# Moving reads, converts and loads in the order of the engines' programs, in an attention and expert kernel

## The edit

In step 2 the pieces `v0` and `k1` trade places, and with them their banks: `k1` is now in bank 1 and `v0` in bank 2. ScalarE's program has one pair of exponentials ahead of `hi_o` in step 0, `hi_ctx` and the read of `q1` ahead of `hi_o` in step 1, and the read of `k1` ahead of `hi_o` in step 2. VectorE does `lo_o` and `stats1` ahead of the last steps of the routing, and the first turn of the loop follows the same order, so that `stats1(2)` comes ahead of the normalising. GpSimd does `root1` ahead of the routing's scatters. The sync queue loads W1R earlier and issues three of the clears ahead of the loads of mask row 1, x 2, x 0 and ctx 2. The second block is made without `no_gpsimd_drain=True`.

```diff
--- before.py
+++ after.py
@@ -233,7 +233,7 @@
         QUADS = PAIRS // 2
         PIECES = ((("v2", 0), ("xt", 1), ("wo", -1)),
                   (("v3", 0), ("q0", 1), ("q1", 1), ("q2", 1)),
-                  (("x2", -1), ("k0", 1), ("lg", -1), ("v0", 1), ("k1", 1)),
+                  (("x2", -1), ("k0", 1), ("lg", -1), ("k1", 1), ("v0", 1)),
                   (("v1", 1), ("k2", 1), ("q3", 1), ("k3", 1)))
         FIRST = ("xt", "q0", "k0", "q1", "k1", "v0", "v1")
         FIRST_BANK = {name: (n - 7) % 3 for n, name in enumerate(FIRST)}
@@ -320,6 +320,8 @@
             for half in range(2):
                 sp.dma_start(B1T[HID * half:HID * half + HID, :], b1).then_inc(s_small, 16)
 
+            sp.dma_start(W1R[:], w1.rearrange("e (p c) h -> p e (c h)", c=KD)).then_inc(s_w1r, 16)
+
             def batch(v, b):
                 return v[bass.ds(b, 1)].rearrange("a p t d -> p (a t) d")
 
@@ -346,19 +348,10 @@
                 rows = lists[part * (NROW // 8):(part + 1) * (NROW // 8), :].rearrange("(t p) r -> p t r", p=P)
                 sp.dma_start(rows, pad[:].unsqueeze(1).broadcast_to([P, NET // 8, ROW])).then_inc(done, 16)
 
-            sp.wait_ge(s_mkok, 1)
-            sp.wait_ge(s_fold, 3)
-            sp.dma_start(maskrow[:], mask[1].partition_broadcast(P)).then_inc(s_mask, 16)
             sp.wait_ge(s_pad, 2)
-            clear(0, s_cleared)
-            sp.wait_ge(s_xn, 4)
-            sp.dma_start(x_in[:], xv[2]).then_inc(s_x, 16)
-            sp.dma_start(xr[:], xv[0]).then_inc(s_res, 16)
-            clear(1, s_cleared)
-            clear(2, s_cleared)
-            sp.wait_ge(s_ct, 2)
-            sp.dma_start(ctx_in[:], cv[2]).then_inc(s_ctx, 16)
-            sp.dma_start(W1R[:], w1.rearrange("e (p c) h -> p e (c h)", c=KD)).then_inc(s_w1r, 16)
+            for part in range(3):
+                clear(part, s_cleared)
+            step_loads(0, False, True, B > 2)
 
             sp.wait_ge(s_wo_lo, 2)
             sp.wait_ge(s_vlo, 2)
@@ -473,10 +466,10 @@
             def iteration(b, prev, prev2, more, nxt=True):
                 if nxt:
                     fold(b + 1)
+                if more:
+                    root1(b + 2)
                 if prev2:
                     listed(b - 2)
-                if more:
-                    root1(b + 2)
                 if prev:
                     root2(b - 1)
                 if nxt:
@@ -820,17 +813,17 @@
                     if s in (1, 2):
                         exp(0, 0)
                     probs_out(b, s, len(here))
+                    if s in (0, 3):
+                        exp(0, 0)
                     if s == 0:
                         if prev:
                             hi_o(b - 1, QUADS - 1)
-                            exp(0, 0)
                             exp(0, 1)
                             read("xt")
                             exp(1, 0)
                             exp(1, 1)
                             read("v2")
                         else:
-                            exp(0, 0)
                             read("v2", "q2")
                             exp(0, 1)
                             read("k2")
@@ -845,20 +838,20 @@
                         exp(1, 0)
                         exp(1, 1)
                         read("q0")
-                        hi_o(b, 0)
                         if nxt:
                             hi_ctx(b + 1)
-                        read("q1", "q2")
+                        read("q1")
+                        hi_o(b, 0)
+                        read("q2")
                     if s == 2:
                         read("x2")
                         exp(0, 1)
                         exp(1, 0)
                         read("k0")
                         exp(1, 1)
+                        read("k1")
                         hi_o(b, 1)
-                        read("k1")
                     if s == 3:
-                        exp(0, 0)
                         exp(0, 1)
                         exp(1, 0)
                         exp(1, 1)
@@ -1143,22 +1136,21 @@
                         route(prev2, b - 2, rows_kept)
                         if nxt:
                             sum_ctx(b + 1)
-                        route(prev2, b - 2, row_places)
                         if prev:
                             lo_o(b - 1, QUADS - 1)
+                        route(prev2, b - 2, row_places)
+                        if more:
+                            stats1(b + 2)
                         route(prev2, b - 2, row_numbers)
-                        if more and prev:
-                            stats1(b + 2)
                         norm(0)
                         if prev:
                             read("xt")
                         norm(1)
-                        route(prev2, b - 2, fills)
                         if not prev:
                             read("xt")
                             lo_wo(0)
-                            stats1(b + 2)
-                        elif more:
+                        route(prev2, b - 2, fills)
+                        if more:
                             apply1(b + 2)
                         if nxt:
                             first_key(b + 1)
@@ -1179,7 +1171,6 @@
                             apply2(b - 1)
                         else:
                             lo_wo(1)
-                            apply1(b + 2)
                     if s == 2:
                         mask(0, 0)
                         mask(0, 1)
@@ -1295,7 +1286,7 @@
         def half(t):
             return slice(HID * t, HID * t + HID)
 
-        with nc.Block(no_gpsimd_drain=True) as block2:
+        with nc.Block() as block2:
 
             @block2.gpsimd
             def _(pool):
```

## The program it belongs to

```python
x = x + xattn(layernorm(x), ctx, ctx, Wq, Wk, Wv, Wo, bo, mask)
    # dots = q kT * SCALE, masked and causal; attn = softmax(dots)
    # out = (attn v) Wo + bo
x = x + ffn(layernorm(x), router_w, router_b, weights1, bias1, weights2, bias2)
    # routed = argmax(logits); y = relu(relu(x w1 + b1) w2 + b2) of the routed expert
```

## Where the time went without the edit

| what | value |
|---|---|
| median of 3 | 1551.43 us (1550.18 to 1555.45) |
| the profiled execution | 1555.45 us, its span 1553.7 us |
| TensorE busy, of the span | 1478.0 us (95%) |
| VectorE busy | 1227.2 us (79%) |
| ScalarE busy | 1013.0 us (65%) |
| GpSimd busy | 361.4 us (23%) |
| mean granted TensorE clock | 0.986 |
| 300 to 1300 us: TensorE busy | 973.60 us |
| 1360 to 1440 us: TensorE busy | 61.37 us of 80 |

### One profiled run, no edit

How to read it: one execution, slowest core, us unless ns; L and a number is a source line. 1 busy time by engine, 2 the same in 40 slices (tenths; PEclk the granted TensorE clock), 3 DMA queues, 4 the chain that set the end, 5 groups by cost and what they waited for, 6 DMA issues and landing times. The chain is left out here.

```text
span 1553.7 us, 44990 instructions
## 1 busy us (share of the span) xinstructions
PE 1478.0 (95%) x14149; PEld 1281.1 (82%) x14150; DVE 1227.2 (79%) x5089; ACT 1013.0 (65%) x3145; POOL 361.4 (23%) x507
## 2 busy tenths in 40 slices
PE   7899999999999999999999999999999999987997
PEld 7788888888888888888888888888888888864775
DVE  5778888888888888888888888888888888765664
ACT  4666766666766667666667667667666676652664
POOL 3112212112112222221111112222211121112777
PEclk9999999999999999999999999999999999997999
DMA  8553000000000000000000000000000000003662
GB/s 280 112 148 114 29 28 22 27 28 21 21 28 28 28 26 22 28 28 21 28 21 25 25 28 28 28 20 28 28 21 28 23 27 14 14 22 105 209 186 56
DMA packets 70405, 77.77 MB, mean 50 GB/s; under 512 B 11351, under 2 KB 64221, under 8 KB 70369
## 3 DMA queue, kind: packets, MB, share of 16 engines
q1 hardware_dynamic: 62546, 60.37, 13.6%
q0 software_dynamic: 7680, 16.93, 3.0%
q10 hardware_dynamic: 144, 0.03, 0.0%
HBM read 47.61 MB, written 33.88 MB: 52 GB/s over the span
## 5 line engine op out<-in xcount | busy, mean ns | idle before, releaser
L788 ACT ACTIVATE Sm<-Sm,mneg 128x128 f32<-128x128 f32 (+1 forms) x1024 | 453.2, 455 | 155.4 <-DVE mneg L1084 155.4
L781 ACT ACTIVATE PT<-psR 128x512 f32<-128x512 f32 x384 | 201.6, 598 | 180.9 <-PE psR L628 177.6
L1084 DVE CUSTOM_DVE_ANT_0 Sm<-psS,MK 128x128 f32<-128x128 f32 (+1 forms) x1024 | 303.3, 352 | 8.0 <-PE psS L583 5.5
L583 PE MATMUL psS<-KT,QT 64*128 64x128 f32 (+1 forms) x2048 | 260.4, 359 | 41.7 <-DVE V L763 38.7
L583 PEld LDWEIGHTS psS<-KT,QT 64*128 64x128 f32 x2048 | 151.3, 187 | 73.1 <-DVE V L763 38.8
L788 ACT ACTIVATION_READ_ACCUMULATOR Sm<-Sm,mneg 128x1 f32 x1024 | 204.6, 200 | 0.0
L649 PE MATMUL psO<-PT,V 128*64 128x256 f32 (+1 forms) x2048 | 196.0, 334 | 0.3 <-DVE OT_lo L1104 0.3
L1090 DVE RECIPROCAL rinv<-rsum 128x4 f32<-128x4 f32 x256 | 44.4, 174 | 190.2 <-ACT Sm L788 183.6
L1099 DVE SCALAR_TENSOR_TENSOR Sm<-Sm,halve,rinv 128x512 f32<-128x512 f32 x256 | 191.3, 747 | 0.0
L649 PEld LDWEIGHTS psO<-PT,V 128*64 128x64 f32 x2048 | 127.3, 137 | 46.7 <-issue 0.8
L628 PEld LDWEIGHTS psR<-ident,Sm 64*128 64x128 f32 x3072 | 145.2, 140 | 21.1 <-DVE Sm L1099 2.5
(11 more groups left out here) (156 smaller groups left out, 3042.8 us busy)
## 6 DMA issues: line engine op xcount, KB each, us to landing
lists<-pad SPq DMA_DIRECT2D x8, 1560.0 KB, 10.2
XS<-lists SPq DMA_DIRECT2D x48, 260.0 KB, 2.8
x_in<-in_x SPq DMA_DIRECT2D x32, 256.0 KB, 3.1
ctx_in<-in_ctx SPq DMA_DIRECT2D x32, 256.0 KB, 2.7
xr<-in_x SPq DMA_DIRECT2D x32, 256.0 KB, 2.6
W2R<-in_L_ffn_weights SPq DMA_DIRECT2D x1, 2048.0 KB
out<-Y,tok POOLq DMA_INDIRECT x96
W2R<-in_L_xattn_Wv SPq DMA_DIRECT2D x2, 512.0 KB, 9.7
```

The lines of the kernel that those rows point to most:

```text
L583: last = nc.tensor.matmul(psS[:, 2 * i + side, o:o + (it + 1) * P], QT[rows, p, it * P:(it + 1) * P], KT[rows, p, 0:(it + 1) * P], start=T ...
L781: nc.scalar.activation(PT[:, s % 2, 512 * k:512 * k + 512], psR[:, k, :], ACT.Copy).then_inc(s_pt, 1)
L788: nc.scalar.activation(v, v, ACT.Exp, bias=mneg[:, s % 2, k:k + 1], scale=-1.0, accum_out=rsum[:, s % 2, k:k + 1]).then_inc(s_exp, 1)
L1084: nc.vector.tensor_tensor_reduce(out=Sm[:, 2 * (s % 2) + i, side, cols], in0=psS[:, 2 * i + side, cols], in1=MK[:, cols], scale=-SCALE, sc ...
```

## On the chip

Run time went up by 0.58%.

The changed kernel took 1561.89 us (median of 4, 1560.02 to 1562.44) against 1552.14 us of the kernel before in the same comparison: a ratio of 1.0058, 95% interval 1.0038 to 1.0079. It is slower by 9.75 us between the medians, and by 6 to 12 us by the interval. The profiled execution took 1560.55 us, with a span of 1558.8 us and a mean granted TensorE clock of 0.986, as before.

What follows compares the result with a forecast made beforehand. TensorE was taken to set the time in the loop. From 1551.4 us, 6 us of loop gain and 2 us of returned slack came off and 2 us for the start went on: 1545 us, range 1523 to 1561 us.

Steps and rivals of the forecast that it cites:

- TensorE sets the time: In the loop, 300 to 1300 us: TensorE busy 973.60 us, its only wait 1.15 us in each of 23 turns for VectorE's copy of V.
- The exchange frees 0.8 us a turn: In the loop, v0 in bank 2 lets TensorE do about 0.8 us of work before needing the copy; about 0.3 us of waiting left.
- ScalarE's two exponentials ahead of OT_hi: Step 0: two exponentials, about 0.9 us, go ahead of OT_hi; output projection expected 0.6 us later, a new wait.
- The moves in steps 1 and 2 have slack: Loop, steps 1 and 2: the moved work was said to have slack; no cost was given.
- The sum of the loop: Loop: about 0.8 - 0.6 = 0.2 us gained a turn, over 31 turns about 6 us.
- hopeful case: Step 0: the new wait is absorbed, the loop gains its full 0.8 us a turn, time near 1526 us.
- dark case: Output projection waits 1.0 us each turn, loop loses 6 us, late load holds up the first batch another 3 us: 1560 us.
- The late load of x 2: At the start: the load falls behind three clears and W1R while VectorE wants it earlier; given 2 us.
- The slack of a queue: Elsewhere, no place named: may return 2 us.
- The drain at the end: At the kernel's end: given nothing.

## Looking back

### Why the prediction was wrong

The main cause of the outcome is the drain of GpSimd at the end of the second block, which the prediction gave nothing. Put alone into the kernel before, it took the time from 1552.75 to 1560.4 us. Taken alone out of the changed kernel, it brought 1561.89 down to 1553.65 us, the time of the kernel before (ratio 1.0007, interval 0.9997 to 1.0016). In the trace the last scatter ends 8.26 us ahead of the span's end with it and 1.65 us without. One queue's wait at the block's line is 6.8 us against 0.2 us. Everything else in the change adds up to about nothing, but only in sum: the exchange of v0 and k1 alone gains 32 us (1520.3 against 1552.75 us), and the other moves take it back.

The prediction was 1545 us with a range of 1523 to 1561, forecast as faster. The time was 1561.89 us, 16.9 us more: 8.2 us of that are the drain. The other 8.7 us are mainly the late scatter in the loop, some 10 us, and a returned slack of 2 us that no run shows, against some 8 us that the exchange gained beyond the forecast. Step by step:

- **TensorE sets the time, and its only wait in the loop is 1.15 us a turn for the copy of V.** Right. It was also worth having: with the exchange of v0 and k1 alone the kernel took 1520.3 us, 32 us less.
- **The exchange frees 0.8 us a turn and leaves a wait of 0.3 us.** The mechanism was right and the size too small. With the exchange alone the turn became 1.05 us shorter, and the wait that is left is 0.2 us.
- **ScalarE's two exponentials ahead of OT_hi (the high part of the attention's output) delay the output projection by 0.6 us a turn.** Right. With OT_hi first again and the drain out, the kernel took 1533.9 us against 1553.65 us, 19.8 us over 29 to 31 turns, or 0.64 to 0.68 us each.
- **The moves in steps 1 and 2 have slack.** Right: no new wait of TensorE appears in these steps. VectorE waits about 1.3 us a turn for OT_hi in step 1, and with that left as it is TensorE doesn't wait for it.
- **The moves around the scatter, in step 0, get no term at all.** Wrong, and this is the missed term in the loop. The read of the output projection from PSUM must come ahead of the next transposes, and it now starts later. It writes stg, from which the scatter of the batch before still reads. GpSimd does another pair of operations ahead of that scatter, and VectorE computes the scatter's row numbers behind stats1. The late scatter adds 0.33 us a turn, some 10 us in all. With the scatter put back to its old place the kernel gained only 4 us, as VectorE's own order then held the same read for 0.22 us.
- **The sum of the loop, 0.2 us a turn gained.** The measured turns are 42.58 us before, 42.54 us after, and 41.54 us with the exchange alone: 1.05 us gained and about 1.0 us given back. The prediction had an absorbed wait in step 0 as its hopeful case and a larger one, 1.0 us, as its dark case; it did not look for a second place. The dark case's 1560 us is near the measured time by luck: that wait's cost was 0.64 to 0.68 us.
- **The late load of x 2 costs 2 us at the start.** Near enough in the time. VectorE waited 12.17 us and TensorE 6.68 us, far more than 2. But with the exchange and this start alone the kernel took 1522.94 us, 2.6 us over the exchange by itself. TensorE's waits from 40 to 83 us were 7.3 us with this start and 4.4 us without, so the long wait takes the place of shorter ones.
- **The slack of a queue may return 2 us elsewhere.** No run shows it. From the exchange alone (1520.3 us) the start and the late scatter lead to 1533.9 us, ScalarE's order to 1553.65 us and the drain to 1561.89 us, and none of these steps gives time back.
- **The drain at the end gets nothing.** Wrong, and it is what made the kernel slower. Without it the time was 1553.65 us, inside the range and within 0.3% of before, though not faster as forecast. The profile of the kernel before has no row for its length, as the option kept it out. It did show that no engine's work could hide it: the last scatter ends 1.65 us ahead of the end of the span, and no engine has an instruction behind it.

In step 0 VectorE stood idle for OT_hi for 0.71 us ahead of OT_lo, while `place`, behind it in the program, had had its input since about 719.93 us and started only at 721.58. The Trainium skill's page "Perfetto Trace Analysis" (section "Tensor Engine Instruction") calls VectorE's, ScalarE's and GpSimd's queues strict FIFO. The trace agrees, with these times. Of the 48.4 us in 1000 us for which VectorE waited for OT_hi, 32.0 us stayed with OT_hi first again in step 0, so 16.4 us belong to this place.

### What to carry to other kernels

When an order is changed for one wait, follow what the engine that is made to wait does next. Its lateness goes on to the next reader of a PSUM bank or a buffer, and a DMA that still reads the buffer may hold the same reader as well. Time each part of a bundle alone: here one line was worth 32 us, and the rest with it took all of that back and 9 to 10 us more. An option at the end of a block is outside every loop and every busy time, so look for it in the gap between the last instruction and the end of the span.

### What the runs showed of the hardware

- The GpSimd drain at the end of a block that issues scatters from GpSimd put 6.6 us between the last scatter and the end of the span (8.2 against 1.6 us), the same in both kernels that had it and gone in both that had not. The sync queue had by then waited for the scatters' landing in all of them. What fills the 6.6 us is not in the trace, and no run tells whether it depends on the scatters.
- Two delays of one read do not add up. With the drain out a turn was 1.03 us longer than with the exchange alone (42.57 against 41.54 us): 0.68 us by the later output projection and the rest by the later read. Of the two things that hold this read, the scatter alone cost 0.33 us a turn and VectorE's order alone 0.2 us (42.42 - 41.54 us, less 0.68), and with both it was 0.35 us (1.03 less 0.68), about as much as with the scatter.
- A scatter of rows from stg landed 2.6 to 2.7 us after the start of its issue (medians), and the issue itself was busy for 1.0 to 1.2 us of that. With two scatters, whose issues start 1.41 us apart (724.31 and 725.72 us in the changed kernel), the next writer of the buffer started at 728.70 us, 2.98 us behind the start of the second.
